# Cross-attention scores from stacked high and low parts of keys and queries, brought in place through DRAM

### What does this kernel compute?

```python
def _L0_xattn_ref(x, context, context_mask, q_w, q_b, kv_w, kv_b, proj_w, proj_b):
    ...
    q = (x @ q_w + q_b).reshape(b, n, h, d)
    kv = (context @ kv_w + kv_b).reshape(b, s, 2, h, d)
    k = kv[:, :, 0]
    v = kv[:, :, 1]
    attn = jnp.einsum('bnhd,bshd->bhns', q, k) * scale
    attn = jnp.where(context_mask[:, None, None, :], -jnp.inf, attn)
    attn = jax.nn.softmax(attn, axis=-1)
    out = jnp.einsum('bhns,bshd->bnhd', attn, v).reshape(b, n, c)
    return out @ proj_w + proj_b
...
x = _layernorm(x + _L0_attn_ref(x, L0_attn_WQ, L0_attn_WK, L0_attn_WV_down, L0_attn_WV_up), axis=-1)
x = _layernorm(x + _L0_xattn_ref(x, ctx_1024, mask_BxS2_bk0, L0_xattn_q_w, L0_xattn_q_b, ...), axis=-1)
x = _layernorm(x + _L0_ffn_ref(x, L0_ffn_router_w, L0_ffn_gate_w, L0_ffn_up_w, L0_ffn_down_w), axis=-1)
```

### Which lines change?

The heads now lie in two parts of eight (128 rows). ScalarE makes the high and VectorE the low part of keys and queries into `k_parts` and `q_parts`; these are written to DRAM and read back into `k_stack` and `q_stack`, whose 96 rows hold, for a pair of heads, keys high, low, high against queries high, high, low; the zeros of `q_stack` keep the two heads apart. Three more rows carry mask and maximum (high and low). So one product of depth 99 and 200 columns gives the shifted scores of a head pair in place of three passes. The score tiles become 16 of one head each. Keys and queries of a batch are made one position earlier, the keys in two halves; the values are made at the end of the position, and their bias is folded into the projection's. The operands are three deep, the exponentials two quads deep. ScalarE evacuates the values, GpSimd makes the low part of the context, and the projection stands in the middle of the position. What was scratch inside the space of the experts' weights has buffers of its own.

```diff
-PARTS = [(0, 5), (5, 5), (10, 6)]
-PR = 96
-MASK_ROW, MAX_ROW = 96, 97
+PARTS = [(0, 8), (8, 8)]
+PR = 128
+PAIRS = N2 // 2
+STACK = 6 * D2
+MASK_ROW, MAX_ROW, ROWS = STACK, STACK + 1, STACK + 3
...
+        k_parts, q_parts = sb("b_k_parts", [PR, 2, 2, SC], F32R), sb("b_q_parts", [PR, 2, 2, S], F32R)
+        k_stack, q_stack = sb("b_k_stack", [ROWS, 3, PAIRS, SC], F32R), sb("b_q_stack", [ROWS, 3, PAIRS, 2, S], F32R)
+        probs = sb("b_probs", [CTX[0][1], 3, 2, 4 * S])
...
+            def queries_out(x):
+                if live(x):
+                    sp.wait_ge(q_evac, x.n + 1)
+                    sp.dma_start(io["queries"][x.p].rearrange("a t r s -> r (a t) s"),
+                                 raw(q_parts[:, :, :, :]).rearrange("r a t s -> r (a t) s")).then_inc(q_out, 16)
+
+            def stack_queries(x):
+                if live(x):
+                    sp.wait_ge(q_out, 16 * x.n + 16)
+                    for copy, part in enumerate((0, 0, 1)):
+                        heads = io["queries"][x.p, part].rearrange("t (j h d) s -> h d (t j) s", j=PAIRS // 2, h=2)
+                        for h in range(2):
+                            r = 2 * D2 * copy + D2 * h
+                            sp.dma_start(raw(q_stack[r:r + D2, x.s, :, h, :]), heads[h]).then_inc(q_in[x.s], 16)
+
+            def keys_out(x, t):
+                if live(x):
+                    sp.wait_ge(k_evac, 2 * x.n + t + 1)
+                    sp.dma_start(io["keys"][x.p, :, t].rearrange("a r s -> r a s"), raw(k_parts[:, :, t, :])).then_inc(k_out[t], 16)
+
+            def stack_keys(x, t):
+                if live(x):
+                    sp.wait_ge(k_out[t], 16 * x.n + 16)
+                    for copy, part in enumerate((0, 1, 0)):
+                        r, j = 2 * D2 * copy, PAIRS // 2
+                        sp.dma_start(raw(k_stack[r:r + 2 * D2, x.s, j * t:j * t + j, :]),
+                                     io["keys"][x.p, part, t].rearrange("(j r) s -> r j s", j=j)).then_inc(k_in[t][x.s], 16)
+
+            def stack_maxima(x):
+                if live(x):
+                    for row, m, made in ((MAX_ROW, max_hi, max_hi_made), (MAX_ROW + 1, max_lo, maxT_evac)):
+                        sp.wait_ge(made, x.n + 1)
+                        sp.dma_start(raw(q_stack[row:row + 1, x.s, :, :, :]).rearrange("o a h s -> o (a h) s"),
+                                     raw(m[:, :])).then_inc(max_in[x.s], 16)
...
+            def position(at):
+                now = at(0)
+                load_x1(at(2))
+                load_context(at(2))
+                load_residual(at(-1))
+                load_mask(at(1))
+                if live(now) and now.p == 0 and not (isinstance(now.n, int) and now.n == 2 * (X * KE - 1)):
+                    fetch(now.n)
...
+                queries_out(at(1))
+                keys_out(at(1), 0)
+                stack_queries(at(1))
+                keys_out(at(1), 1)
+                stack_keys(at(1), 0)
+                stack_keys(at(1), 1)
+                stack_maxima(now)
...
-                        for part, (h0, n) in enumerate(PARTS):
-                            cols = blk[0:PR, p, S * h0:S * (h0 + n)].rearrange("r (h s) -> r h s", h=n)
-                            pool.tensor_tensor(cols, raw(q[:, part, :]).unsqueeze(1).to_broadcast([PR, n, S]),
-                                               block_of[:, h0:h0 + n].unsqueeze(2).to_broadcast([PR, n, S]),
-                                               ALU.mult).then_inc(blk_ready, 1)
...
+            def position(at):
+                if live(at(-3)):
+                    pool.wait_ge(slot_steps, 4 * at(-3).n + 3)
+                inverse_root(at(-2))
+                scatter(at(-3))
+                context_lo(at(2))
...
+            def keys(x, t):
                 if t == 0:
-                    if first(b):
-                        pe.wait_ge(ones_set, len(ROWS))
-                    pe.wait_ge(k_evac, 3 * b + 3)
-                    pe.wait_ge(mask_in[p], 24 * slot(b, p))
-                pe.wait_ge(blk_ready, 6 * b + part + 1)
+                    if first(x):
+                        pe.wait_ge(w_split, 1)
+                    pe.wait_ge(c_split, x.n + 1)
+                    pe.wait_ge(q_evac, x.n + 1)
+                else:
+                    pe.wait_ge(k_evac, 2 * x.n + 1)
...
-                for i, (k, q) in enumerate(passes(k_hi, k_lo, q_hi, q_lo)):
-                    last = pe.matmul(exp_ps[e % 2][0:n, 0:w], k[0:MAX_ROW + 1, p, part, c0:c0 + n],
-                                     q[0:MAX_ROW + 1, p, col:col + w], start=(i == 0), stop=(i == 2))
+                if e == 0:
+                    pe.wait_ge(max_in[x.s], 32 * x.third + 32)
+                wait(pe, exp_done, 12 * x.n + e - 1)
+                for i in range(2):
+                    last = pe.matmul(exp_ps[e % 2][0:n, 2 * S * i:2 * S * i + 2 * S], k_stack[:, x.s, 2 * r + i, c0:c0 + n],
+                                     q_stack[:, x.s, 2 * r + i, :, :].rearrange("r h s -> r (h s)"), start=True, stop=True)
...
+            def position(at):
+                now, coming, then, old, far = at(0), at(1), at(-1), at(-2), at(2)
+                if live(coming):
+                    queries(coming)
+                for e in range(12):
+                    if live(then):
+                        shifted(then, e)
+                    if live(now):
+                        for t in range(4 * e // 3, 4 * (e + 1) // 3):
+                            rows(now, t)
+                    if e in (1, 3) and live(coming):
+                        keys(coming, e // 3)
+                    if e in (4, 7, 10) and live(then):
+                        attend(then, (e - 4) // 3)
+                    if e == 5 and live(old):
+                        project(old)
+                    if e == 9 and live(old):
+                        turn(old)
+                    if e == 11 and live(old):
+                        route(old)
+                if live(then):
+                    attend(then, 3)
+                if live(far):
+                    turn_x1(far)
+                if live(coming):
+                    values(coming, 0)
+                if live(old):
+                    slots(old)
+                if live(now):
+                    maxima(now)
+                if live(coming):
+                    values(coming, 1)
+                    values(coming, 2)
+                if live(then):
+                    sums(then)
...
+            def queries_hi(x):
+                act.wait_ge(q_ready, x.n + 1)
+                wait(act, q_out, 16 * x.n)
+                for t in range(2):
+                    last = act.activation(q_parts[:, 0, t, :], front_ps[:, S * t:S * t + S], ACT.Identity, bias=q_bias[:, t:t + 1])
+                last.then_inc(q_hi_made, 1)
+
+            def keys_hi(x, t):
+                act.wait_ge(k_ready, 2 * x.n + t + 1)
+                wait(act, k_out[t], 16 * x.n)
+                act.activation(k_parts[:, 0, t, :], front_ps[:, 0:SC], ACT.Identity, bias=k_bias[:, t:t + 1]).then_inc(k_hi_made, 1)
+
+            def values_out(x, turn):
+                i = VALUES[turn]
+                n = CTX[i][1]
+                act.wait_ge(v_ready, 3 * x.n + turn + 1)
+                wait(act, attended, 4 * (x.n - 1))
+                act.activation(v[0:n, x.p, i, :, 0:D2], stream_ps[i][0:n, 0:E].rearrange("c (h d) -> c h d", h=N2),
+                               ACT.Copy).then_inc(v_evac, 1)
+
...
+            def keys_lo(x, t):
+                dve.wait_ge(k_hi_made, 2 * x.n + t + 1)
+                dve.scalar_tensor_tensor(out=k_parts[:, 1, t, :], in0=front_ps[:, 0:SC], scalar=k_bias[:, t:t + 1],
+                                         in1=raw(k_parts[:, 0, t, :]), op0=ALU.add, op1=ALU.subtract).then_inc(k_evac, 1)
+
+            def queries_lo(x):
+                dve.wait_ge(q_hi_made, x.n + 1)
+                for t in range(2):
+                    last = dve.scalar_tensor_tensor(out=q_parts[:, 1, t, :], in0=front_ps[:, S * t:S * t + S], scalar=q_bias[:, t:t + 1],
+                                                    in1=raw(q_parts[:, 0, t, :]), op0=ALU.add, op1=ALU.subtract)
+                last.then_inc(q_evac, 1)
+
...
+            def position(at):
+                now, coming, then, old = at(0), at(1), at(-1), at(-2)
+                if live(coming):
+                    queries_lo(coming)
+                if live(now):
+                    maxima(now, 0, 2)
+                if live(coming):
+                    keys_lo(coming, 0)
...
+                if live(now):
+                    maxima_lo(now, then)
+                if live(old):
+                    chosen_slots(old)
+                if live(then):
+                    divide(then)
```

More of the change, by code:

```diff
@@ L442, in _ @@
                       (0, later_weights_lo)])
+Batch = namedtuple("Batch", "n p s half third")
 def cross_attention(nc, io, mem):
-    wq, wp, tally = mem["q_w"], mem["p_w"], mem["tally"]
```

(172 more changed lines are left out.)

548 lines of the change are left out of this document (212 added, 336 removed).

### Where does the old version spend its time?

One profiled execution on the slowest core, in us unless ns is written; L12 is line 12 of the kernel. 1 busy time (PEld: TensorE's weight loads), 2 busy tenths in 40 slices (PEclk: granted clock), 3 DMA queues, 4 the chain that ended last, 5 costly groups with the idle time before them and its releaser, 6 DMA issues. The chain is left out here.

```text
span 1528.5 us, 33838 instructions
## 1 busy us (share of the span) xinstructions
PE 1405.4 (92%) x10594; PEld 1198.0 (78%) x10595; DVE 1047.0 (68%) x2485; ACT 710.9 (47%) x2193; POOL 543.2 (36%) x483
## 2 busy tenths in 40 slices
PE   6999999999947999999999999999999629999997
PEld 5899989999846888888888888888888417777775
DVE  6888988899845777777777777777777313434433
ACT  7888778878713344344344344344444202222221
POOL 2454454545536234334334334324324121212122
PEclk9999999999987999999999999999999759999999
DMA  3212221222123121101111101111110061001000
GB/s 145 50 43 58 66 60 37 64 62 65 33 65 97 52 66 56 52 21 55 53 40 55 53 21 55 53 42 53 53 30 17 9 214 42 30 28 31 31 28 13
DMA packets 74859, 80.13 MB, mean 52 GB/s; under 512 B 43625, under 2 KB 64585, under 8 KB 74282
## 3 DMA queue, kind: packets, MB, share of 16 engines
q1 hardware_dynamic: 69530, 64.71, 15.3%
q0 software_dynamic: 3968, 7.63, 1.7%
q10 hardware_dynamic: 1296, 7.01, 1.3%
HBM read 66.84 MB, written 12.99 MB: 52 GB/s over the span
## 5 line engine op out<-in xcount | busy, mean ns | idle before, releaser
L829 ACT ACTIVATE down<-b_bank 120x300 f32<-120x300 f32 (+3 forms) x384 | 193.7, 504 | 274.2 <-PE b_bank L726 269.9
L970 DVE TENSOR_REDUCE b_neg_max<-b_bank 125x1 f32<-125x361 f32 (+1 forms) x416 | 212.9, 530 | 103.3 <-PE b_bank L708 103.0
L644 POOL TENSOR_TENSOR b_q_hi<-b_qT_hi,b_block_of 96x500 fp32r<-96x500 f32 (+1 forms) x96 | 109.2, 1161 | 443.9 <-DVE b_qT_hi L912 443.9
L331 POOL TENSOR_TENSOR a_diag<-a_probs,a_ident 100x800 f32<-100x800 f32 x64 | 124.9, 1951 | 219.6 <-ACT a_probs L286 215.4
L286 ACT ACTIVATE a_probs<-a_scores,a_neg_max 100x100 f32<-100x100 f32 x512 | 185.6, 366 | 3.9 <-DVE a_share L378 2.1
L1186 PE MATMUL c_bank<-gate_up,c_x_T 128*128 x512 | 158.5, 463 | 0.6 <-ACT c_x_T L1236 0.6
L708 PE MATMUL b_bank<-b_k_hi,b_q_hi 97*125 97x362 f32 (+1 forms) x416 | 142.7, 346 | 2.9 <-DVE b_neg_max L970 1.9
L726 PE MATMUL b_bank<-b_q_hi,b_k_hi 98*120 98x300 f32 (+3 forms) x384 | 142.7, 372 | 0.3
L1186 PEld LDWEIGHTS c_bank<-gate_up,c_x_T 128*128 128x128 f32 x512 | 95.7, 192 | 49.2 <-issue 2.5
L726 PE MATMUL b_bank<-b_q_hi,b_k_lo 98*120 98x300 f32 (+3 forms) x384 | 132.8, 346 | 0.0
L726 PE MATMUL b_bank<-b_q_lo,b_k_hi 98*120 98x300 f32 (+3 forms) x384 | 132.4, 345 | 0.0
(11 more groups left out here) (185 smaller groups left out, 3397.7 us busy)
## 6 DMA issues: line engine op xcount, KB each, us to landing
a_shareT<-shares SPq DMA_DIRECT2D x128, 100.0 KB, 2.9
down<-in_ctxT SPq DMA_DIRECT2D x32, 362.0 KB, 3.0
gate_up<-in_gate_up SPq DMA_DIRECT2D x15, 704.0 KB, 5.5
gate_up<-x SPq DMA_DIRECT2D x64, 100.0 KB
down<-in_down ACTq DMA_DIRECT2D x8, 768.0 KB, 9.2
c_x_tile<-sorted SPq DMA_DIRECT2D x32, 128.5 KB, 2.1
a_x_raw<-in_xT SPq DMA_DIRECT2D x9, 400.0 KB, 4.1
a_x_nat<-in_x SPq DMA_DIRECT2D x8, 400.0 KB
```

Of the source, the lines that this page charges most:

```text
L331: pool.tensor_tensor(diag[:, c % 2].rearrange("s i b t -> s (i b) t"), probs[:, c % 2].rearrange("s i b t -> s (i b) t"), eye, ALU.mult).t ...
L644: pool.tensor_tensor(cols, raw(q[:, part, :]).unsqueeze(1).to_broadcast([PR, n, S]), block_of[:, h0:h0 + n].unsqueeze(2).to_broadcast([PR, ...
L829: act.activation(probs[0:n, j, col:col + w], exp_ps[e % 2][0:n, 0:w], ACT.Exp).then_inc(exp_done, 1)
L970: dve.tensor_reduce(neg_max[0:w, t:t + 1], stream_ps[t % 3][0:w, 0:S2], AX_X, ALU.max, negate=True).then_inc(max_done, 1)
```

### How long did it take before?

| | |
|---|---|
| median of 3 runs | 1531.93 us (1531.2 to 1533.65) |
| the profiled execution's own time | 1530.35 us |
| its span | 1528.5 us |
| busy over the span: TensorE matmul / weight load | 1405.4 us (92%) / 1198.0 us (78%) |
| VectorE / ScalarE / GpSimd | 1047.0 us (68%) / 710.9 us (47%) / 543.2 us (36%) |
| moved by DMA | 80.13 MB, 52 GB/s mean |
| granted TensorE clock, mean | 0.97 |

### Faster or slower?

The kernel now needs 10.0% more time.

| | before | after |
|---|---|---|
| median | 1531.57 us (1530.01 to 1533.65, 4 runs) | 1685.28 us (1682.53 to 1685.33, 4 runs) |
| span of the profiled execution | 1528.5 us | 1683.3 us |
| granted TensorE clock, mean | 0.97 | 0.874 |

The ratio is 1.0998, with a 95% interval of 1.0979 to 1.1017: the kernel is 10% slower. The forecast was 1420 us, with a range of 1362 to 1480.

The account below looks back on a forecast made before the run. TensorE was taken to set the pace in cross-attention, VectorE nearly tying: 17.8 us plus 1.3 of waits gives 19.1 a batch; 1532 - 118 over 32 batches + 10 for the start = 1424, predicted 1420 us, range 1362 to 1480.

Parts of the forecast that it names:

- TensorE's work: Cross-attention, per batch: key products save 1.06 us, query parts 0.4, shifted scores 4.0; score tiles add 0.5; 22.8 becomes 17.8.
- VectorE at 15.4 us: Cross-attention, per batch: three more maxima of 0.53 us, less value bias, context's low half and a third of key/query evacuations.
- The waits: TensorE per batch: key product waits for low queries, maxima pass a transfer before shifted scores; 1.3 us allowed.
- the sum: Cross-attention estimate: TensorE's 17.8 us a batch, waits added for the period, 32 batches saving 118 us, start costing 10: 1424.
- 19.1 were forecast: Cross-attention period per batch in us: 17.8 of TensorE work with 1.3 allowed for waits.
- The start: Before the first scores: one more position, larger fills and a round trip through DRAM cost about 10 us.
- The way to slower that I named: SyncE's ordered issues, two DRAM round-trip waits and late low queries form one chain: 24 us a batch, near 1580; slower 0.08.
- SyncE's 22 transfers: SyncE's queue per batch: about 22 transfers at 0.72 us, about 16 us, in order with waits, just under the 19.1 period.
- the same chain: SyncE's ordered issues, two waits for DRAM round trips and late low queries, longer than the old batch: 24 us.

### Why was the prediction wrong?

**The main cause.** The forecast was faster, 1420 us; measured were 1685.28 us against 1531.57, a ratio of 1.0998 (1.0979 to 1.1017). The time went into TensorE's waits and the half clock behind them, above all into one: GpSimd now makes the context's low part right when VectorE normalizes an earlier batch, and VectorE's normalization takes 2.56 us there instead of 0.51 (medians). TensorE, next in line to turn the normalized rows, stands for 2.6 us, and then works for 7.0 us at a granted clock of 0.53. With that one pair put in another order on GpSimd (and the context's high part two exponentials earlier on ScalarE) the kernel took 1536.97 us: 148 of the 154 us came back. Shown by that run. That run moves as many bytes by DMA as the changed kernel (156.79 and 156.80 MB; the kernel before 80.13), so the added transfers are not the main cause. In the middle of the stage (24 batches) a batch took 22.8 us before, 28.1 in the changed kernel and 22.3 in that run; against the changed kernel TensorE stood still for 2.5 us less and was busy for 3.4 us less with the same work.

**TensorE's work: nearly right.** I said that the three passes of the shifted scores become one, that a 200-column pass costs 0.11 us and that a batch has 17.8 us of TensorE work left. With the context's low part in the other order and the wait for the low queries filled with products that nobody reads, a batch showed 0.10 us a pass and 20.49 us busy at full clock, 2.45 of them filling: 18.0 us. (Over 24 batches of that run it is 20.8 less 2.45, so 18.3.) The 17.8 was reckoned from the batch's 22.8 us; from the 22.4 that TensorE was busy the same saving gives 17.4, which is 0.6 to 0.9 too little. VectorE at 15.4 us was right too: 15.12 in that batch.

**The waits: this step failed.** I wrote "I allow 1.3 us". In the middle of the stage TensorE stands still for 5.5 us a batch, against 0.4 before. Between 800 and 1000 us it waited 23.1 us for the low queries and 17.9 us for the normalization. I had seen the first, and named its cause (VectorE makes the low queries only behind the division, of which the reciprocal alone takes 2.66 us), but not its size. The second I had not seen at all: I moved the subtraction from VectorE to GpSimd in the sum and took off its 0.9 us, and did not ask what it would run beside.

**The clock: a missing term.** The sum used full-clock durations for all that was left. In the kernel before TensorE was busy for 22.4 of 22.8 us and the clock was 1.00; with the new waits it is 0.81 over a batch. With 26 unread products a batch put in the two waits, and nothing else changed, the clock was 0.99 and the kernel took 1601.83 us, 83 less for more work. The page "TensorE: Matmul & The Clock Gate" of the Trainium skill, section "HAM oscillation — how this bites in real kernels", tells of a kernel whose waits between bursts of products put the clock back to the lower level each time. The trace agrees for the waits for the normalization, all 17 between 640 and 1100 us (in one batch 0.57 and 0.53 behind the two waits, near the 1.2 GHz level, and 1.00 ahead of them); it does not for each wait for the low queries, as after one of 2.3 us the clock stayed at 1.00.

Put together for a batch in the middle: 18.3 us of work at full clock, 5.5 of standing still, and 4.3 that the same work takes longer (busy 22.6 instead of 18.3), which is the clock, make the 28.1 us; 19.1 were forecast. The run with the filled waits bears the last term out: it gained 3.8 us a batch though the filling, an estimated 5.3 us, took the place of only 4.7 us of standing still.

**The start: mis-sized.** I put 10 us for it. The first batch's place is known 29 us later than before. The first key product begins at 481.6 us instead of 463.0, behind two instructions of 7.3 and 4.1 us by which VectorE sets rows of the new operands once, and a position more lies ahead of the first result.

**The way to slower that I named was the wrong one.** I saw ordered transfers through DRAM, at 24 us a batch, and put SyncE's 22 transfers at about 16 us; in one batch they took 11.6. With the keys brought back twice, 4.4 us more of SyncE's queue, a batch grew by 0.3 us (the whole kernel by 26, of which 16 at the start). The low queries, which I counted to the same chain, did cost: with GpSimd's other order and, on top, the low queries between two halves of the reciprocal the kernel took 1503.47 us, a further 33 less, and 0.9809 (0.9782 to 0.9836) of the kernel before. So the change does save TensorE time that can be had, 1.9% with these edits. That it doesn't reach 1420 is in part the start (the first batch's place still comes 25 us later than before), in part that VectorE's maxima, late behind the division, then hold TensorE, and in part one batch of six. There, where the changed kernel's loop of six positions comes round, a batch took 27 to 30 us instead of 20, about 26 us in all, with idle time on several engines for which the profile shows no cause. The changed kernel has the same (33 us instead of 27); the kernel before, with a loop of two positions, has it nowhere. The prediction had no term for it.

**What is shown and what isn't.** Shown by runs: the clash of order, the cost of the clock, the wait for the low queries, and that the transfers don't set the period of the changed kernel. By the trace alone: the later start, and the long batch in six. Open: what exactly holds VectorE, and what the engines wait for where the loop comes round.

### What carries over to other kernels?

When work leaves the engine that sets the pace, look up what that engine will wait for next, and price the wait twice: its length, and the clock behind it. When an elementwise instruction is moved to GpSimd, look at what VectorE does at that moment, not only at the busy time that it loses. The order of two instructions on an engine that is 22% busy, with one on ScalarE moved to suit, was worth 148 us here. And look at batches one by one: a mean over all of them hid that one in six is longer, and that the last ones are shorter.

### What did the runs show of the hardware?

- VectorE's normalization (256 elements in SBUF, two scalars) took 0.41 us alone, and 2.56 us beside a subtraction of GpSimd of 1.72 us. It had begun 0.68 us before that one's recorded start, time enough to be done, and still ended 0.16 us behind it. Beside GpSimd's indirect transfer alone (with the subtraction moved) it took 0.41. With the subtraction cut into two of 0.95 us, one right behind the other, it stood through both, 2.70 us in all.
- Not every GpSimd instruction costs VectorE that much. In the kernel before, the same normalization ran beside products of 1.01 to 1.13 us on GpSimd, also without a gap between them, and took 0.40 to 0.53 us in 23 of 32 batches, and 0.89 to 1.32 us in seven, in which it ended 0.15 or 0.16 us behind the second product.
- The Trainium skill's "SBUF — State Buffer", section "SBUF: two separate sides", says that GpSimd and VectorE (for some kinds of its instructions) share a pair of ports by an exclusive lock, held for the whole instruction by whichever starts first, while the other stands still. The trace agrees in that VectorE ended just behind a GpSimd instruction wherever it was held. It does not agree in who goes first, since by the recorded starts VectorE did, nor with standing through the second of two; the measurement decides, and why is open. The recorded starts on GpSimd are rough.
- After standing still for 2.2 and 2.6 us, TensorE's clock was 0.57 and 0.53 over the next 3.8 and 7.0 us, and it came back to 0.99 while TensorE was busy. After another wait of 2.3 us it stayed at 1.00 for the next 12.85 us. Unread products in the waits kept it at 0.99 over the stretch from 600 to 1100 us.
